# Joint mask, degree factors and row statistics of a GNN kernel's last stage: SBUF or PSUM

## The edit

Before the last stage the joint mask (`joint`) and the two degree factors (`ndinv`, `n2dinv`) are copied from SBUF to PSUM, 128x196 each, and `z_rows` and `pick_joints` read them there. The row sums and the inverse deviations of `finish` are written to PSUM in place of the SBUF tile `st`. The squares' sums and their deviation (`st[:, 7, :]`) stay in SBUF. The PSUM columns used are those of banks that the earlier stages have done with.

```diff
+        joint_ps = bank[0][:, 0:T]
+        nd_ps = bank[0][:, T:2 * T]
+        n2d_ps = nd2_ps
+        f_sum_ps = bank[2][:, 0:C]
+        f_rstd_ps = bank[2][:, C:2 * C]
...
-                at.done(dve.tensor_tensor(Z[s][:, :, D:2 * D], S[:, cols, :], over_f(ndinv[:, cols], C), ALU.mult))
-                dve.tensor_tensor(Z[s][:, :, 2 * D:3 * D], T1[:, cols, :], over_f(n2dinv[:, cols], C),
+                at.done(dve.tensor_tensor(Z[s][:, :, D:2 * D], S[:, cols, :], over_f(nd_ps[:, cols], C), ALU.mult))
+                dve.tensor_tensor(Z[s][:, :, 2 * D:3 * D], T1[:, cols, :], over_f(n2d_ps[:, cols], C),
                                   ALU.mult).then_inc(v_z, 1)
...
-                at.done(dve.tensor_tensor(picked[0], S[:, cols, :], over_f(joint[:, cols], C), ALU.mult))
-                at.link(dve.tensor_tensor(picked[1], T1[:, cols, :], over_f(joint[:, cols], C), ALU.mult))
+                at.done(dve.tensor_tensor(picked[0], S[:, cols, :], over_f(joint_ps[:, cols], C), ALU.mult))
+                at.link(dve.tensor_tensor(picked[1], T1[:, cols, :], over_f(joint_ps[:, cols], C), ALU.mult))
...
-                norm_sum(at, cr, st[:, 6, :], C)
-                centre(cr, cr, st[:, 6, :], C).then_inc(v_fxc, 1)
+                norm_sum(at, cr, f_sum_ps, C)
+                centre(cr, cr, f_sum_ps, C).then_inc(v_fxc, 1)
...
-                invert(at, st[:, 7, :], st[:, 7, :], C)
+                invert(at, f_rstd_ps, st[:, 7, :], C)
...
-                scaled(o_ring[:, s, :, :], cr, st[:, 7, :], C).then_inc(v_o, 1)
+                scaled(o_ring[:, s, :, :], cr, f_rstd_ps, C).then_inc(v_o, 1)
...
+            at.done(dve.tensor_copy(joint_ps, joint[:, :]))
+            at.done(dve.tensor_copy(nd_ps, ndinv[:, :]))
+            at.link(dve.tensor_copy(n2d_ps, n2dinv[:, :]))
             z_rows(at, 0, 0)
```

## What the kernel has to compute

```python
def reference(x, src, dst, edge_attr_4, edge_weight, ...):
    edge_index = jnp.stack([src, dst])
    x = _layernorm(x + _L0(x, edge_index, ...))        # edge MLP 64-64-128-64-32, mean over the edges of a node
    x = _layernorm(x + _L1(x, edge_index, edge_weight, W, b))
    return x

def _L1(x, edge_index, edge_weight, W, b):
    deg = segment_sum(edge_weight, dst)
    dinv = where(deg > 0, rsqrt(max(deg, 1e-12)), 0.0)
    w_hat = -dinv[dst] * edge_weight * dinv[src]
    prop = lambda v: segment_sum(w_hat[:, None] * v[src], dst)
    Tx1 = prop(x)
    Tx2 = 2.0 * prop(Tx1) - x
    return relu(x @ W[0] + Tx1 @ W[1] + Tx2 @ W[2] + b)
```

## Where the time went without the edit

| | before |
|---|---|
| median of 3 runs | 1371.82 us (1371.17 to 1372.31) |
| the profiled execution: time, span | 1374.21 us, 1372.4 us |
| GpSimd busy | 1009.6 us (74%), 994 instructions |
| VectorE busy | 809.6 us (59%), 2056 instructions |
| TensorE busy | 541.0 us (39%), 2429 instructions |
| ScalarE busy | 308.6 us (22%), 572 instructions |
| chain that ended last | GpSimd 64%, issue 22%, DMA 4%, VectorE 3%, TensorE 3% |
| scatters of the last stage, line 517 | 196, from 1101.09 us on |

### One profiled run, no edit

How to read it: one execution, slowest core, us unless ns; L and a number is a source line. 1 busy time by engine, 2 the same in 40 slices (tenths; PEclk the granted TensorE clock), 3 DMA queues, 4 the chain that set the end, 5 groups by cost and what they waited for, 6 DMA issues and landing times.

```text
span 1372.4 us, 11941 instructions
## 1 busy us (share of the span) xinstructions
PE 541.0 (39%) x2429; PEld 400.9 (29%) x2429; DVE 809.6 (59%) x2056; ACT 308.6 (22%) x572; POOL 1009.6 (74%) x994
## 2 busy tenths in 40 slices
PE   0276444555455545422231322222221366455410
PEld 0144222333332332321221222222221266455400
DVE  4678556665565557577777774666764465333420
ACT  0133222222222221222222221222221122111100
POOL 4777777777777777277777775777777777777775
PEclk9988777767777777656565555565555555555555
DMA  1100000000000001121221221111110000000000
GB/s 25 48 14 13 19 20 19 20 19 20 19 19 13 19 19 31 37 74 67 74 74 45 74 74 37 61 60 60 60 33 32 4 10 11 11 11 11 11 11 9
DMA packets 43828, 44.16 MB, mean 32 GB/s; under 512 B 26257, under 2 KB 40458, under 8 KB 43786
## 3 DMA queue, kind: packets, MB, share of 16 engines
q1 hardware_dynamic: 12298, 32.89, 6.5%
q0 software_dynamic: 31488, 10.89, 4.8%
HBM read 26.52 MB, written 22.48 MB: 36 GB/s over the span
## 4 chain that ended last, share of the span: by engine, by line
POOL 64%; issue 22%; DMA 4%; DVE 3%; PE 3%; SPq 3%; POOLq 0%; ACT 0%; DVEq 0%; ACTq 0%
POOL x_ring L447 26%; POOL y_ring L447 25%; POOL out_dram L517 13%; DMA brow<-in_L_gnn_b_dram 2%; DMA y_ring<-y_by_slot,si_ring 2%; PE bank L717 1%; SPq L354 1%; PE bank L707 0%; PE bank L588 0%; DVE sc_in L1200 0%; DVE sc_out L1119 0%; SPq L344 0%; SPq L345 0%; DMA y_by_slot<-j_y,j_i 0%; SPq L339 0%
## 5 line engine op out<-in xcount | busy, mean ns | idle before, releaser
L447 POOL DMA_INDIRECT y_ring<-y_by_slot,si_ring x392 | 392.7, 1002 | 123.9 <-issue 123.3
L447 POOL DMA_INDIRECT x_ring<-in_x_dram,si_ring x196 | 210.4, 1073 | 59.7 <-issue 59.4
L447 POOL DMA_INDIRECT x_ring<-in_x_dram,di_ring x196 | 200.9, 1025 | 60.6 <-issue 60.6
L517 POOL DMA_INDIRECT out_dram<-o_ring,di_ring x196 | 200.2, 1022 | 61.1 <-issue 60.5
L1105 DVE TENSOR_SCALAR_CACHE_REDUCE hits<-bank,src 128x196 f32<-128x196 f32 x196 | 82.1, 419 | 167.2 <-PE bank L564 162.8
L671 PE MATMUL bank<-ident,x1d 128*128 128x128 f32 x196 | 43.0, 375 | 271.8 <-DVE x1d L1187 271.8
L671 PEld LDWEIGHTS bank<-ident,x1d 128*128 128x128 f32 x196 | 34.2, 198 | 275.1 <-issue 258.5
L717 PE MATMUL bank<-wf,ZT 128*128 128x32 f32 x392 | 87.9, 392 | 29.7 <-ACT ZT L942 29.7
L717 PEld LDWEIGHTS bank<-wf,ZT 128*128 128x128 f32 x392 | 88.1, 332 | 35.2 <-ACT ZT L942 35.2
L573 PE MATMUL bank<-ident,x_ring 128*128 128x128 f32 x98 | 27.6, 429 | 158.9 <-DMA x_ring<-in_x_dram,si_ring 153.9
L1107 DVE TENSOR_SCALAR_CACHE_REDUCE hits<-bank,src 128x196 f32<-128x196 f32 x196 | 81.9, 418 | 0.2
(11 more groups left out here) (238 smaller groups left out, 1385.2 us busy)
## 6 DMA issues: line engine op xcount, KB each, us to landing
xin<-in_x_dram SPq DMA_DIRECT2D x13, 960.0 KB
out_dram<-od SPq DMA_DIRECT2D x13, 960.0 KB
y_by_slot<-T SPq DMA_DIRECT2D x28, 224.0 KB, 1.9
y_ring<-y_by_slot,si_ring POOLq DMA_INDIRECT x392
x_ring<-in_x_dram,di_ring POOLq DMA_INDIRECT x196, 2.4
x_ring<-in_x_dram,si_ring POOLq DMA_INDIRECT x196, 2.4
out_dram<-o_ring,di_ring POOLq DMA_INDIRECT x196, 2.1
brow<-in_L_gnn_b_dram SPq DMA_DIRECT2D x1, 192.0 KB
```

The lines of the kernel that those rows point to most:

```text
L447: nc.gpsimd.indirect_dma_start(out=ring, out_offset=None, in_=table, in_offset=bass.IndirectOffsetOnAxis(ap=idx[:, s, k:k + 1], axis=0), b ...
L517: nc.gpsimd.indirect_dma_start(out=out[:, :], out_offset=bass.IndirectOffsetOnAxis(ap=di_ring[:, s, k:k + 1], axis=0), in_=o_ring[:, s, k, ...
```

## A guess before measuring

The prediction took GpSimd's scatters to set the last stage's time; 8 us of stretched scatters plus 0.8 us of gathers less 0.3 us for copies gave 1371.8 - 8.5 = 1363.3 us, between 1361.6 and 1367.5 us, chance of faster 0.91.

## Timing with the edit

The edit hardly moved the run time (-0.45%).

The changed kernel takes 1364.98 us (median of 6 runs, 1364.56 to 1366.78), against 1371.49 us for the kernel before in the 6 runs beside them (1370.31 to 1372.31): 6.5 us less, a ratio of 0.9955 with a 95% interval of 0.9942 to 0.9968, which is 4.4 to 8.0 us.

A forecast was written before the change was run, and what follows sets the result against it.

The forecast's parts named there:

- GpSimd issues the 196 scatters of the stage without a wait for data: Last stage, line 517: every gap before a scatter is issue; VectorE waits 9 us for scatters in each chunk.
- The stage is 8.6 us longer than 196 undisturbed scatters: Scatter stage: 261.3 us against 252.7 us undisturbed; the 8.6 us are stretched scatters, about 8 us of which go.
- five in a row at each chunk boundary: VectorE lines 1187, 1466, 1467, 1474, 1475, both inputs in SBUF: two scatters beside them take 1.32 and 1.30 us, not 0.98.
- The addition of the joint sums: Small VectorE addition that keeps two SBUF inputs; the reason given for expecting about 8 of the 8.6 us.
- Three gathers ahead of the stage: Gathers of 1.41, 1.11 and 1.31 us before the scatters meet the same passes and give back up to 0.8 us.
- The three copies into PSUM: About 354 ns each, in VectorE's idle 11.35 us before line 1200; cost at most 0.3 us on GpSimd.
- The sum, 8 + 0.8 - 0.3 = 8.5 us: Scatters 8 us plus gathers 0.8 us less copies 0.3 us: 1371.8 - 8.5 = 1363.3 us.
- The way to the other side: Any dense VectorE run stretches scatters; nothing given back, copies cost 0.3 us, 1372.3 us; chance of no change 0.07, slower 0.02.

## Looking back

### Why the prediction was right, and where its sum was large

The main cause of the measured 6.5 us (4.4 to 8.0) is the one forecast. The scatters of GpSimd set the last stage, and those that began beside a VectorE pass with both inputs in SBUF were held up; with one input of each of these passes of 128x448 in PSUM, none is. From the first scatter to the last the stage shrank from 261.31 to 253.63 us, and the mean scatter from 1022 to 983 ns. Eight more VectorE products in 11 of the 14 chunks, added to the changed kernel, cost nothing with one input in PSUM (1364.38 us against 1364.98 us without them) and 8.1 us with both in SBUF (1372.46 us).

- *GpSimd issues the 196 scatters of the stage without a wait for data, and VectorE has time to spare.* Right: 54 us of additional passes fitted into VectorE's waits without a scatter starting late. (Two of the 196 gaps before are put down to VectorE and not to "issue" as the prediction has it, but they are no longer than the others, 0.30 us.)
- *The stage is 8.6 us longer than 196 undisturbed scatters; all of that is stretching, and about 8 us of it go.* The mechanism was right, the split was not. The 8.6 us held one gap of 1.64 us instead of 0.30 us, about 1.3 us, which the prediction counted as part of the collision. It stands ahead of the 114th scatter in every kernel profiled, with or without passes of two SBUF inputs, and the gather loops have it at the same place; the change can't reach it. What could go was 7.2 us of stretched scatters. That 7.7 us of stage time went, so near to the forecast, is in part luck: some 0.4 us of it is that the undisturbed scatters, too, were 2 to 3 ns longer in that one trace of the kernel before.
- *The passes that do it are five in a row at each chunk boundary.* One was overlooked: `centre` later in the chunk had two SBUF inputs as well, and 4 of the 26 stretched scatters began beside it, 0.7 us in all. The change moved one of its inputs (the row sums), so this went with the rest. The two lines from the kernel before:

```profile
1107.58 0.62 DVE L1179 SCALAR_TENSOR_TENSOR corr<-st,corr 128x448 f32<-128x448 f32 x1
1107.88 1.18 POOL L517 DMA_INDIRECT out_dram<-o_ring,di_ring  x1 [0.30 <-issue]
```

- *The addition of the joint sums keeps two SBUF inputs and leaves a rest of the stretching.* It cost nothing in the kernel after, because no scatter began beside it at the wrong moment there. Where one did, in the kernel with the mask and the factors alone in PSUM, that scatter took 1.03 us.
- *Three gathers ahead of the stage give back 0.8 us.* Right in the trace: all three (1.41, 1.11 and 1.31 us before) fall to 1.00 us.
- *The three copies into PSUM cost up to 0.3 us.* They cost nothing visible. They ran at 1069.9 to 1070.8 us, just ahead of the idle time of VectorE that the prediction names, which shrank from 11.35 to 9.88 us; the copies alone, with all inputs read from SBUF, gave the time of before (1372.32 against 1372.51 us).
- *The sum, 8 + 0.8 - 0.3 = 8.5 us.* From the start of stage C (the last gathers ahead of the scatters) to the end, the first trace of the kernel before took 9.0 us more than the trace after, and a second one 8.0 us more; stretched scatters and gathers come to 8.1 and 8.0 us. The further 1 us of the first trace is that of the undisturbed gathers and scatters. The paired runs gave 6.5 us, with 8.0 us at the end of the interval. Runs of one kernel spread over as much as 4 us (1369.93 to 1374.07 us with the copies alone), and in the traces the start of stage C alone lies between 834.8 and 838.2 us from kernel to kernel, where no experiment changed anything. Whether the missing 1.5 us are such scatter between runs or are taken back ahead of stage C isn't settled; the changed kernel with the added products from PSUM, compared with another set of runs of before, gave 7.6 us.
- *The way to the other side, that any dense run of passes stretches scatters,* was tested and is wrong: none of the added products from PSUM stretched one.

The Trainium skill, "SBUF — State Buffer", section "Who interferes with whom", says that a VectorE instruction with two SBUF inputs contends with a GpSimd instruction that reads SBUF, because its second input comes through a read interface that both share, and that one with at most one SBUF input, outside the modes in which VectorE uses two ports, does not. The traces agree in both halves, with the indirect DMA as the GpSimd instruction: with the products from SBUF 31 scatters were stretched beside them, with the same products from PSUM none. That the shared read interface is the means, and that it is the read of the row numbers that waits, no run here shows.

### What to carry to other kernels

Where GpSimd issues indirect DMAs back to back and sets the time, look in the timeline for those longer than the rest, and at which VectorE pass runs as they begin; if both of its inputs lie in SBUF, put the smaller one (a mask, a factor, a row statistic) into PSUM: the passes here took no longer from there (612 to 624 ns on the mean against 616 to 628 ns). Size the gain by the stretched instructions alone, and before counting a long gap as part of it, check whether it also comes where no such pass runs.

### What the runs showed of the hardware

- The hold-up ends with a pass and not with the run of passes. In the kernel before, all 26 stretched scatters had a pass with two SBUF inputs under way as they began and still 0.12 us later; all but the first ended about 0.86 us after that pass did (a pass ending 0.46 us after the scatter's start made it 1.32 us long, one ending 0.25 us after it 1.11 us). An undisturbed one ends 0.98 us after its start, so a pass that is over within 0.12 us costs it nothing, and the next pass of the run, which follows at once, does not hold it any longer.
- The hold-up goes both ways. In the kernel before, two scatters began, by the records, 0.007 and 0.020 us after the start of a pass with two SBUF inputs; they kept 0.98 us, and it was the pass that grew, from 0.62 us to 0.66 and 0.68 us. A third began 0.027 us after the start of such a pass and waited for its end, 1.45 us. So a few hundredths of a us decide which of the two waits; that it is the one that reaches some shared point second is the natural reading, and not shown. All three came out the same in the second trace of the kernel before and with the copies alone; with an input in PSUM, a scatter that began 0.009 us after a pass left it at 0.61 us. The first and the third of them:

```profile
1141.64 0.66 DVE L1474 TENSOR_TENSOR cz<-S,joint 128x448 f32 x1
1141.65 0.98 POOL L517 DMA_INDIRECT out_dram<-o_ring,di_ring  x1 [0.30 <-issue]
...
1215.94 0.62 DVE L1474 TENSOR_TENSOR cz<-S,joint 128x448 f32 x1
1215.97 1.45 POOL L517 DMA_INDIRECT out_dram<-o_ring,di_ring  x1 [0.30 <-issue]
```

- So the price of a pass depends on its phase: at the boundary around 1196 us five passes in a row cost two scatters 0.33 us each. The phase repeats, because VectorE waits there for scatters that have landed (9.35 us in that chunk) and in most chunks starts about 0.16 us ahead of one; 26 stretched scatters came in each of three traces with all inputs in SBUF.
- VectorE copies of 128x196 from SBUF to PSUM (0.35 us) stretched no gather beside them.
